# The place of one tile's norm on ScalarE, and the form of the clip on VectorE

## The edit

In slot 3 the logarithm and exponential of the third tile (s - 1 = 2) are issued before the squares of the fourth. In slot 4 there are no squares, so the fourth tile's norm, in the same new block, keeps its place. For slots 1 and 2 nothing moves. The clip, which was a tensor with a constant in the instruction, is now a tensor with a tensor of constants that is filled once at the start.

```diff
@@ tiles
+        least = sb("least", [2, HA])
@@ ScalarE
                         n = s - UNIT
+                        if s in (NT - 1, NT):
+                            act.wait_ge(*step("t_clip", i, 4 * l + s))
+                            f(rqk[:, s - 1], ssq[:, s - 1], ACT.Ln).then_inc(sem("t_rln"), 1)
+                            act.wait_ge(*step("t_rln", i, 4 * l + s))
+                            f(rqk[:, s - 1], rqk[:, s - 1], ACT.Exp, scale=-0.5).then_inc(sem("t_r"), 1)
                         if s < NT:
                             for kind, name in enumerate(("q", "k")):
...
                                 f(sq[:, kind, :], b[:, :], ACT.Square).then_inc(sem("t_sq"), 1)
-                        if 1 <= s <= NT:
+                        if s in (1, 2):
                             act.wait_ge(*step("t_clip", i, 4 * l + s))
@@ VectorE
+            done(v.memset(least[:, :, :], 1e-24))
...
-                            v.tensor_scalar(ssq[:, s], ssq[:, s], 1e-24, None, ALU.max).then_inc(sem("t_clip"), 1)
+                            v.tensor_tensor(ssq[:, s], ssq[:, s], least[:, :, :], ALU.max).then_inc(sem("t_clip"), 1)
```

More of the change, by code:

```diff
@@ L1526, in _ @@
             run(pool, prologue, scan, head, stage_b, finish)
-SETUP = 7 + 4 + 3 + 2 + TAPS + 1 + 2 + len(TABLES) * NL
+SETUP = 8 + 4 + 3 + 2 + TAPS + 1 + 2 + len(TABLES) * NL
 def shape_constants():
```

## What the kernel has to compute

```python
def l2norm(t):
    return t / jnp.clip(jnp.linalg.norm(t, axis=-1, keepdims=True), 1e-12)
...
q = l2norm(q) * qs
k = l2norm(k) * ksc
q, k = rotary_xpos(q, k)
o = local_attention(q, k, v)
```

## Where the time went without the edit

| | |
|---|---|
| time, median of 3 runs | 4225.0 us (4222.4 to 4226.27) |
| profiled execution, its time | 4227.29 us |
| profiled execution, its span | 4225.4 us |
| TensorE matmul busy | 3257.8 us (77%) |
| VectorE busy | 2527.5 us (60%) |
| ScalarE busy | 2565.7 us (61%) |
| GpSimd busy | 1720.2 us (41%) |
| mean granted TensorE clock | 0.908 |
| chain that ended last | PE 39%, DVE 17%, issue 15%, ACT 14%, POOL 13% |

### Profiler output for the unedited kernel

How to read it: one execution, slowest core, us unless ns; L and a number is a source line. 1 busy time by engine, 2 the same in 40 slices (tenths; PEclk the granted TensorE clock), 3 DMA queues, 4 the chain that set the end, 5 groups by cost and what they waited for, 6 DMA issues and landing times.

```text
span 4225.4 us, 57448 instructions
## 1 busy us (share of the span) xinstructions
PE 3257.8 (77%) x17248; PEld 1932.0 (46%) x17248; DVE 2527.5 (60%) x4239; ACT 2565.7 (61%) x5843; POOL 1720.2 (41%) x1428
## 2 busy tenths in 40 slices
PE   4677878787778777777787787777877777877776
PEld 2354444444445444444444445444444444545443
DVE  6565665656556565665656656575565655656543
ACT  4466666665666656566655666656666566565555
POOL 2353452535434353353533525244253542435332
PEclk9799999998989989898988989989899898999999
DMA  2000000000000000000000000000000000000000
GB/s 81 3 1 1 6 1 6 1 1 6 1 6 1 1 6 1 6 1 2 6 1 6 1 7 1 1 6 1 6 1 1 6 1 6 1 1 3 1 3 3
DMA packets 18387, 20.57 MB, mean 5 GB/s; under 512 B 768, under 2 KB 17152, under 8 KB 17792
## 3 DMA queue, kind: packets, MB, share of 16 engines
q1 hardware_dynamic: 18048, 16.44, 1.2%
HBM read 12.24 MB, written 4.19 MB: 4 GB/s over the span
## 4 chain that ended last, share of the span: by engine, by line
PE 39%; DVE 17%; issue 15%; ACT 14%; POOL 13%; DMA 0%; POOLq 0%; DVEq 0%; ACTq 0%; SPq 0%
PE bank L560 8%; PE bank L622 5%; ACT Pm L1044 5%; POOL hc L1446 4%; POOL oT L1513 4%; PE bank L798 3%; POOL oT L1505 3%; PE bank L782 3%; DVE tmp L1359 2%; DVE hst L1218 2%; PE bank L528 2%; DVE bank L1210 2%; DVE mx L1373 2%; PE bank L610 2%; PE bank L731 2%
## 5 line engine op out<-in xcount | busy, mean ns | idle before, releaser
L1446 POOL TENSOR_TENSOR hc<-hst,Cs 128x512 f32<-128x512 f32 x512 | 654.5, 1278 | 1086.8 <-DVE hst L1218 1021.7
L1218 DVE TENSOR_TENSOR_SCAN hst<-dA,bank 128x512 f32<-128x512 f32 x512 | 624.9, 1220 | 126.0 <-ACT dA L906 63.5
L560 PE MATMUL bank<-W,xs 128*128 128x512 f32 x960 | 498.7, 667 | 21.4 <-DVE tmp L1359 19.7
L912 ACT COPY Cs<-bank 128x512 f32<-128x512 f32 x512 | 299.3, 585 | 292.5 <-PE bank L543 262.4
L543 PE MATMUL bank<-parts,sel 96*128 96x512 bf16 x1024 | 352.9, 415 | 140.1 <-ACT Cs L912 66.0
L1044 ACT ACTIVATE Pm<-bank,mx 128x128 f32<-128x128 f32 x1024 | 362.7, 371 | 153.6 <-DVE mx L1373 153.6
L1520 POOL TENSOR_TENSOR Pm<-Pm,rinv 128x512 f32<-128x512 f32 x256 | 266.1, 1039 | 457.4 <-DVE rinv L1377 448.8
L1505 POOL TENSOR_TENSOR oT<-tmp 128x512 f32<-128x512 f32 x256 | 325.0, 1270 | 233.8 <-DVE tmp L1359 172.3
L1210 DVE TENSOR_TENSOR bank<-u,bank 128x512 f32<-128x512 f32 x512 | 349.9, 683 | 103.3 <-PE bank L543 102.3
L906 ACT ACTIVATE dA<-delta,neg_a 128x512 f32<-128x512 f32 x512 | 372.7, 728 | 49.1 <-DVE hst L1218 48.2
L528 PE MATMUL bank<-C,hc 128*128 128x128 f32 x2048 | 347.1, 297 | 38.5 <-POOL hc L1446 37.0
(11 more groups left out here) (223 smaller groups left out, 6287.9 us busy)
## 6 DMA issues: line engine op xcount, KB each, us to landing
W<-wpack SPq DMA_DIRECT2D x1, 4498.0 KB, 13.4
x_tok<-x SPq DMA_DIRECT2D x16, 256.0 KB, 2.9
out<-xa SPq DMA_DIRECT2D x16, 256.0 KB, 2.2
rot<-tables SPq DMA_DIRECT2D x2, 512.0 KB, 16.0
wc_f<-taps SPq DMA_DIRECT2D x1, 1024.0 KB, 19.4
C<-cpack SPq DMA_DIRECT2D x1, 721.0 KB, 14.6
Pm<-mask SPq DMA_DIRECT2D x1, 320.0 KB, 15.0
tmp<-rowpack SPq DMA_DIRECT2D x1, 256.0 KB, 17.3
```

Source lines behind the costliest of these rows:

```text
L560: mm(b[:, :], weights, rhs, start=True, stop=True).then_inc(full(ring, job), 1)
L1218: v.tensor_tensor_scan(o, a, b, 0.0, ALU.mult, ALU.add).then_inc(sem("a_h"), 1)
L1446: g_.tensor_tensor(hc[:, k % 2, :], hst[:, k % 2, :], Cs[:, k % 2, :], ALU.mult)\
```

## Timing with the edit

Change in run time: -0.38%.

The changed kernel took 4208.75 us (median of 13 runs, 4206.63 to 4213.98), the kernel before beside it 4226.16 us (13 runs, 4215.38 to 4233.45). The ratio is 0.9962, 95% interval [0.9953, 0.9971]: about 17 us faster. 65 us were forecast, and the time lies 0.75 us above the range.

What follows compares the result with a forecast made beforehand. The path was taken to pass between engines in an attention layer's four tiles. Up to 80 us plus about 32, at most 112, nearly half taken back, left 65 us: 4160 us, range 4110 to 4208.

Steps and rivals of the forecast that it cites:

- The step: VectorE's clip before the norm's logarithm: as tensor with tensor it takes 0.2 to 0.4 us, whatever GpSimd does.
- the short clip: Three clips in a stretch where VectorE is full give 1 us a layer, about 32 us, partly the same time.
- The order's term: Third tile's logarithm and exponential moved ahead on ScalarE: GpSimd's last scaling 2.5 us earlier, up to 80 us over 32 layers.
- the other side: Where VectorE is behind, ScalarE's squares wait for the clip: 1.4 us a layer, ending at 4270 us; slower 0.03.
- net thief: The paired stage's other work, TensorE's own work and its clock take back nearly half of at most 112 us.

## Afterwards

### Why the prediction was right in direction and wrong in size

**The main cause.** The gain was 17 us and not 65 mainly because the clip did not get shorter. The step said: VectorE's tensor-with-tensor operations keep their length beside GpSimd, so a clip in that form takes 0.2 to 0.4 us, for 1 us a layer. It took 754 ns at the median, against 764 before, and with the new clip alone the kernel's time had a ratio of 1.0 [0.9984, 1.0015]. The neighbours from which I argued read one operand from PSUM (a bank) and one from SBUF; the clip reads both from SBUF. That difference decides. Written as a maximum over pairs, one operand from SBUF, the clip took 185 to 188 ns beside the same GpSimd instructions, and the kernel 4164.7 us instead of 4208.75.

That a short instruction fares otherwise than a long one is not the reason: a sum of 512 columns with both operands in SBUF is held too. The tiles' views after the change, first the sum, then the rotation's first product, with one operand from PSUM:

```profile
L1417 DVE TENSOR_TENSOR x1b<-x1b,tmp x16: 692/1640/1641, 451.7 to 4200.0; 128x512 f32<-128x512 f32 x16
...
L1361 DVE TENSOR_TENSOR tmp<-bank,rot x256: 665/680/693, 263.6 to 4142.6; 128x512 f32<-128x512 f32 x128
```

The sum took 1636 to 1641 ns in the 14 places where GpSimd was at work, 692 and 693 ns in the two where it was not. The product stood beside GpSimd 212 times and never took more than 693 ns.

The Trainium skill has this rule in SBUF — State Buffer, section Who interferes with whom: a VectorE instruction with two SBUF inputs contends with a GpSimd instruction that reads SBUF, one with at most one SBUF input outside the two-port modes doesn't, and on trn2 the reduction never does; an instruction of the kind tensor_scalar, the clip with a constant, can enter a two-port mode and then contends. The traces agree: the clip with a tensor was held (754 ns), the product with one SBUF input was not (680 ns), the reduction was not (186 ns), and the clip with a constant was held (764 ns); in which mode that one ran no trace shows.

**Luck in the number.** With the unheld clip the kernel is 61 us faster than before, close to the 65 us forecast. But the sum did not get there by its own terms. It took 80 us for the order and 32 us for the short clip and kept 65 of the 112; in that proportion the order's share is 46 us, and it gave 17, and the clip's is 19 us, and the unheld clip gives 44 on top of the new order. Nor are the 44 us all time of the clips: at full clock three of them give 0.74 us in a first layer, near my 1 us, and the kernel with the unheld clip also ran at a mean clock of 0.912 to 0.916 of full speed, the changed kernel at 0.903 to 0.905. Why its clock was higher is open.

**The order's term was mis-sized.** With the new order and the old clip the kernel took 4208.86 us, so the move of logarithm and exponential gave all of the 17 us. I had put up to 80 us on it, 2.5 us in each of 32 layers, and about half of that into the forecast. Means over the third to thirteenth sequence, us:

| stretch | first layer, before | after | second layer, before | after |
|---|---|---|---|---|
| first to fourth tile's rotation | 18.28 | 17.51 | 20.09 | 19.86 |
| fourth rotation to the fourth tile's scaling | 7.93 | 6.35 | 6.82 | 5.93 |
| fourth rotation to the first unit's maximum | 6.79 | 6.78 | 6.18 | 6.34 |
| fourth rotation to the second unit's maximum | 12.42 | 11.03 | 11.62 | 10.31 |
| second to eighth unit's maximum | 21.93 | 21.91 | 24.83 | 25.35 |
| eighth unit's maximum to the next layer's first rotation | 37.48 | 39.13 | 111.62 | 110.91 |

Up to the second unit's maximum the two layers of a sequence won 3.7 us together, partly by the clock: the first layers had half clock there for 3.4 us on average before and for none after. Behind it 1.4 us were given back. Four things cut the term.

- *The layer I read was not the usual one.* There GpSimd sat idle for 4.26 us before the third tile's scaling, but TensorE's projections before it ran at a mean clock of 0.81 of full speed. The same layer one sequence later, at 1.00, had 1.42 us of idle time. Only 4 of the 32 layers had more than 4 us; the mean is 2.6. The total of 126.6 us in 64 waits did not bear me out either: 42.1 us of it, 32 waits, belong to the first tile, and 37.9 stayed.
- *The wait went, but not all of it arrived.* The fourth tile's scaling, counted from that tile's rotation, came 1.6 us earlier in the first layers and 0.9 in the second ones, not 2.5; in a first layer at full clock 1.3.
- *The first score unit did not wait for GpSimd.* Its maximum starts 6.8 us after the fourth tile's rotation in the first layers of both kernels, and no earlier in the second ones. The transposes ahead of it wait for a bank that this rotation frees, 1.1 to 1.2 us of idle TensorE in the trace of before; the chain of waits, followed back from later units, did not show that.
- *The second unit has a next bound near by.* In a first layer at full clock its maximum came 4.96 us after the first's before, waiting for TensorE. After, it is 4.25 us, without that wait, and from the fourth unit to the fifth 4.17 us in both kernels: maximum, exponentials, reciprocal, a step of the scan, next maximum. So there the change wins 0.7 us and no more. In the second layers it wins 1.3 us, and VectorE still waits 1.16 us for TensorE. With two of ScalarE's copies cut from 0.58 to 0.27 us the kernel took 4207.85 us, and the 4.25 us became 4.19: ScalarE is not what closes the loop. That VectorE's scan step does is read from the timeline and wasn't tested by taking it away.

**What the prediction named as the other side came true in one place.** It said that where VectorE is behind, the squares wait for the clip and VectorE waits for the squares. In the last sequence, which has no partner stage to fill the gap, it is so. Timeline there, after:

```profile
4063.20 1.26 POOL L1512 TENSOR_TENSOR oT<-tmp 128x512 f32<-128x512 f32 x1 [0.17 <-POOL oT L1520]
...
4063.24 1.26 DVE L1373 TENSOR_TENSOR ssq<-ssq,least 128x16 f32<-128x16 f32 x1
...
4064.53 0.22 ACT L1002 ACTIVATE rqk<-ssq 128x16 f32<-128x16 f32 x1 [0.52 <-DVE ssq L1373]
...
4064.90 1.06 ACT L1011 ACTIVATE Pm<-bank 128x512 f32<-128x512 f32 x2
4065.57 0.69 DVE L1361 TENSOR_TENSOR tmp<-bank,rot 128x512 f32<-128x512 f32 x1 [1.07 <-ACT Pm L1011]
```

GpSimd holds the clip for 1.26 us, the squares stand behind it, and VectorE idles 1.07 us where before it idled 0.48. The first to fourth rotation took 15.34 us instead of 14.74. The sequence took 148.36 us after and 141.80 before; with the old order in it alone 144.76, and the kernel 4204.28 us. So the order cost 3.6 us there: 0.6 us in each of two layers, and the rest goes with the clock, at half for 27.3 us of the sequence after the change and for 20.5 us with the old order in it. With the unheld clip that stretch takes 14.75 us in the new order too, and the sequence 144.49 us: held clip and new order together make this part of the loss. About 3 us stay in both experiments.

**The clock was no net thief in the middle.** In the third to thirteenth sequence TensorE was at half clock for 47.8 us of each after the change and for 48.1 us on average before. From the end of a sequence's first layer to the second layer's first rotation it took 6.46 us, against 4.7 to 5.2 before, with half clock for 5.1 us of it against 0.4 to 1.7: 1.3 to 1.8 us given back. Other stretches had less half clock than before. In the last sequence it stayed a loss: half clock for 27.3 us against 6.8 before. Over the whole profiled execution it was 804.9 us against 781.4, and the last sequence has 20.5 us of the difference.

**What was right:** the direction, that the third tile's norm could run earlier (its scaling came 1.6 us earlier in the first layers and 3.1 in the second ones, counted from the fourth rotation) and nearly without waiting (0.52 us in each layer of the last sequence), that GpSimd's third-tile waits would go, and that a short clip has worth on this path.

### What to carry to other kernels

Before an instruction is rewritten to escape a neighbour engine, compare it with neighbours whose operands lie in the same memories, not only of the same kind: two operands from SBUF and one from PSUM behave differently here. A wait read from one layer should be looked up in a second one with the clock beside it, and every consumer of the result checked for what else it waits for: here the first score unit did not wait for it and gained nothing. A held instruction costs more where the program puts other work behind it (15.34 us in place of 14.74 in the last sequence's layers), so shorten it before moving work behind it.

### What the runs showed of the hardware that I had not expected

A VectorE instruction of 16 columns took between 174 and 1257 ns by what GpSimd ran beside it, while a reduction of twice the elements read took 185 to 188 ns in the same places.

TensorE's clock went with the program's timing, and not in the same way in each sequence. With the old order the third to thirteenth sequences took from 254.6 to 260.9 us, each with the same instructions and half clock for 37.5 to 54.6 us of it; with the new one 255.9 to 256.1 us, each with 47.8 us. The new order alone does not make it even: with the unheld clip as well they took 252.9 to 256.1 us, with 41.0 to 47.8 us. The kernel's own times spread likewise: 18 us before, 7 us after. In the last sequence the stretches below, of before and then of after, ran nearly the same instructions; the mean clock was 0.98 and then 0.91.

```profile
4077.60:4219.40 141.80, 104.79 (x644) 60.19 (x642) 63.14 (x122) 82.70 (x238) 53.60 (x48) 0.98 0.00 1
```

```profile
4049.80:4198.20 148.40, 112.05 (x645) 64.51 (x643) 61.34 (x122) 83.07 (x238) 54.01 (x49) 0.91 0.00 1
```

TensorE's busy time is 7.3 us longer there after the change. In both kernels the clock is either at full speed (2.4 GHz) or at half (1.2 GHz). Why a pattern with more half clock follows from the new timing in that sequence stays open.
